# Attention values made two steps at a time, in a fused attention and feed-forward kernel

### What is the reference?

```python
xn = layernorm(x)                                    # x: [8, 4096, 1024]
q, k, v = split(xn @ w_qkv, 3); q = q * 64 ** -0.5   # 16 heads of 64
# query i sees keys j with i-255 <= j <= i
attn = softmax(where(mask, q @ k.T, -max)) @ v
h = silu(xn @ (w_gate / 127).T) * (xn @ (w_up / 127).T)   # int32 weights, 3072 hidden
y = x + attn @ w_out + h @ (w_down / 127).T
```

### What was edited?

The values of steps `k-4` and `k-3` are now both issued in each even step, instead of those of `k-3` in every step; in the stage behind, the last four are issued as two pairs. On VectorE the copy of the values' bank comes behind the recip and the maxima of its step instead of ahead of them. The transposed P gets three buffers instead of two.

```diff
-    probsT = A("probsT", [128, 2, 6, 128], BF16)
+    probsT = A("probsT", [128, 3, 6, 128], BF16)
...
-                                     probsT[:, K % 2, 3 * a + c, :],
+                                     probsT[:, K % 3, 3 * a + c, :],
...
                         scores(b, k)
                         if k >= 2:
                             transposes(b, k - 2)
-                        if k >= 3:
+                        if k >= 4 and k % 2 == 0:
+                            values(b, k - 4)
                             values(b, k - 3)
...
                             e.wait_ge(S["ac_pt"], NSTEP * b + NSTEP - 2 + gr)
                             if gr < 2:
                                 transposes(b, NSTEP - 2 + gr)
-                            values(b, NSTEP - 3 + gr)
+                            if gr != 1:
+                                values(b, NSTEP - 4 + gr)
+                                values(b, NSTEP - 3 + gr)
...
-                e.activation(out=probsT[:, K % 2, :, :],
+                e.activation(out=probsT[:, K % 3, :, :],
...
                         k = gr // 3
-                        if k >= 5 and k % 2 == 1:
-                            attn_copy(b, k - 5)
                         if k >= 1:
                             recips(b, k - 1)
                         mask_max(b, k)
+                        if k >= 5 and k % 2 == 1:
+                            attn_copy(b, k - 5)
```

### What did one profiled run look like?

The page is one execution under the profiler, slowest core; times in us unless marked ns, Lnnn a source line. Parts: engine busy times, 40 slices in busy tenths (PEclk is TensorE's granted clock), DMA queues, the critical chain, the costliest instruction groups (busy, mean ns, idle before and its releaser), DMA issues.

```text
span 1946.3 us, 26945 instructions; the slowest of 8 cores (1941.8 to 1946.3 us)
## 1 busy us (share of the span) xinstructions
PE 1740.8 (89%) x10688; PEld 897.9 (46%) x10688; DVE 890.0 (46%) x1946; ACT 716.1 (37%) x1669; POOL 512.9 (26%) x953
## 2 busy tenths in 40 slices
PE   5988899889998899988998889988899888998889
PEld 2444444444444444444444444444444444444444
DVE  3476323673146721576115761157602676026651
ACT  2344304552145521455124551245512454025540
POOL 5133201441024410234102341034310343103330
PEclk9999999999999999999999999999999999999999
DMA  9955672556626665356753567445582565915555
GB/s 188 166 98 98 118 164 44 109 109 123 137 44 119 109 126 123 61 104 118 133 105 74 101 112 146 89 87 104 103 156 71 91 116 98 162 54 88 95 91 118
DMA packets 67951, 211.90 MB, mean 109 GB/s; under 512 B 7664, under 2 KB 7792, under 8 KB 67312
## 3 DMA queue, kind: packets, MB, share of 16 engines
q0 software_dynamic: 44352, 159.40, 49.4%
q1 hardware_dynamic: 23472, 50.77, 8.7%
HBM read 352.75 MB, written 16.78 MB: 190 GB/s over the span
## 4 chain that ended last, share of the span: by engine, by line
PE 52%; DVE 28%; ACT 16%; issue 2%; DMA 1%; POOL 0%; SPq 0%
PE PG L284 11%; ACT eprobs L447 10%; PE PG L370 9%; PE PG L404 8%; DVE th L582 7%; DVE hT L587 7%; PE PG L288 6%; DVE attnT L528 4%; PE PS L404 4%; ACT th L482 4%; DVE negmax L512 4%; PE PG L424 3%; DVE PS L509 3%; ACT probsT L440 2%; PE PT L404 2%; PE PV L404 2%
## 5 line engine op out<-in xcount | busy, mean ns | idle before, releaser
L370 PE MATMUL PG<-xnT,ring 128*128 128x512 bf16 x3072 | 721.9, 385 | 0.0
L370 PEld LDWEIGHTS PG<-xnT,ring 128*128 128x128 bf16 x3072 | 294.2, 99 | 313.7 <-issue 19.3
L189 POOL DMA_DIRECT2D ring<-ws x288 | 163.1, 566 | 1011.9 <-PE PG L370 681.6
L447 ACT ACTIVATE eprobs<-PS,negmax 128x320 bf16<-128x320 f32 x512 | 265.1, 523 | 299.4 <-DVE negmax L512 299.4
L215 POOL TENSOR_SCALAR mprobs<-eprobs,recip 128x320 bf16<-128x320 bf16 x512 | 264.9, 525 | 362.2 <-DVE recip L520 362.1
L440 ACT ACTIVATE probsT<-PT 128x768 bf16<-128x768 bf16 x256 | 207.7, 811 | 272.2 <-PE PT L329 272.2
L339 PE MATMUL PV<-probsT,vring 128*128 128x128 bf16 x1536 | 129.4, 220 | 165.8 <-DVE attnT L528 165.8
L463 ACT ACTIVATE qz<-PG 64x512 bf16<-64x512 f32 x128 | 75.7, 592 | 464.2 <-PE PG L284 462.7
L512 DVE TENSOR_REDUCE negmax<-PS 128x1 f32<-128x320 f32 x512 | 227.0, 485 | 8.9
L582 DVE SCALAR_TENSOR_TENSOR th<-th,PG 128x512 f32<-128x512 f32 x192 | 130.6, 680 | 213.4 <-ACT th L482 213.4
L284 PE MATMUL PG<-xnT,wqk_sb 128*128 128x512 bf16 x1024 | 224.3, 381 | 1.3 <-ACT xnT L434 1.3
(11 more groups left out here) (59 smaller groups left out, 1208.0 us busy)
## 6 DMA issues: line engine op xcount, KB each, us to landing
ring<-ws POOLq DMA_DIRECT2D x288, 512.0 KB, 6.3
xs<-x SPq DMA_DIRECT2D x64, 256.0 KB, 5.1
y<-xs SPq DMA_DIRECT2D x64, 256.0 KB, 4.7
xs<-x SPq DMA_DIRECT2D x28, 512.0 KB, 4.5
wqk_sb<-wqk POOLq DMA_DIRECT2D x16, 256.0 KB, 12.9
x<-x SPq DMA_DIRECT2D x4, 512.0 KB, 8.4
wv_sb<-wv POOLq DMA_DIRECT2D x2, 1024.0 KB, 26.6
wo_sb<-wo POOLq DMA_DIRECT2D x2, 1024.0 KB, 53.9
```

What stands on the lines that cost most here:

```text
L370: m = e.matmul(P[bank], wpiece(n % RING)[:, w, d, :], xnT[:, d, :], start=(d == 0), stop=(d == 7))
L447: e.activation(out=eprobs[:, K % 2, a, :], in_=P[4 + a][:, 0:KW], func=AF.Exp, bias=negmax[:, K % 2, a:a + 1], accum_out=sums[:, K % 2, a: ...
```

### How fast was the old version?

| what | before |
| --- | --- |
| median of 3 runs (lowest to highest) | 1999.37 us (1946.78 to 2172.17) |
| profiled execution's own time | 1948.21 us |
| its span, slowest core | 1946.3 us |
| PE busy (matmul) | 1740.8 us, 89% |
| PEld, DVE, ACT, POOL busy | 897.9, 890.0, 716.1, 512.9 us |
| chain that ended last | PE 52%, DVE 28%, ACT 16% |

### What was expected?

TensorE sets the pace in the gate-and-up stage, waiting almost only for the copy of the values' bank. 1946.3 - 165.8 + 35 is about 1816 us, said as 1820, range 1785 to 1880; 0.93 faster by over 2%.

### What happened to the run time?

New time over old: 0.916, so faster.

The changed kernel takes 1784.0 us, the median of 4 runs (1783.45 to 1784.53), which is 0.916 of the time before, with a 95% interval of 0.914 to 0.918. The ratio leaves out the disturbed executions of the kernel before, which lift its own median to 1973.72 us. The profiled execution took 1783.45 us.

The account below looks back on a forecast made before the run.

Parts of the forecast that it names:

- The step that held: Gate-and-up stage: nearly all of the values' 165.8 us wait for VectorE's copy of their PSUM bank leaves the path.
- over 3 us of matmuls to hide in: Values pairs come one step after the copy that frees their bank, giving that copy over 3 us of matmuls.
- The step that held in kind and size: Scores wait for the previous step's exponentials where an hT product delays the mask: 0.35 us each fourth step, 22 us.
- a chain of 3.85 us: Scores to end of second exponential behind an hT product: mask begins 1.78 us after scores instead of 0.47; 3.85 us.
- an odd step of about 3.5 us: Length of an odd step without values: about 5.56 - 1.5 - 0.5 = 3.5 us, the 0.5 estimated for six products.
- 64 waits of 0.35 us: New waits of scores for exponentials, some 0.35 us in each fourth step, 64 times, 22 us.
- the allowance of 35 us: All waiting expected to come back on TensorE: 22 us of scores' waits plus later transposes and gate products, 35 us.
- later transposes and gate products: Further waits on TensorE, allowed for with the scores' 22 us within the 35 us.
- the copy's new place: On VectorE the recip and the maxima no longer stand behind the copy; no size given.
- The other way out that the forecast named: Score chain limits every second step: 1.2 us waits in 128 odd steps, near 1940 us; chance 0.05 within 2%.

### Why was the prediction right in its mechanism and too careful in one term?

The main cause of the outcome: TensorE no longer stands in front of the values for the copy of their PSUM bank. Before, that wait was 165.8 us in 112 waits; after, no such wait is in the trace, and the span fell by 164.7 us. One of these waits in the kernel before (start us, duration us; in brackets the idle time and its releaser):

```profile
884.76 0.51 PE L339 MATMUL PV<-probsT,vring 128*128 128x128 bf16 x6 [1.53 <-DVE attnT L528]
```

When the wait was put back with the values still made in pairs (the copy made one step later), it measured 263.0 us and the kernel took 2115.28 us, so it is the wait and not the pairing as such that the time follows.

The step that held: the 165.8 us would leave the path nearly whole, because the copy gets over 3 us of matmuls to hide in. They left it whole. The room is smaller than that in a step that has an hT product (VectorE's product that finishes a chunk of hidden values) ahead of the mask: there the copy ended at 811.59 us, 0.52 us before the values began.

The step that held in kind and size: a part would come back as scores that wait for the exponentials, where an hT product delays the mask. The forecast was a chain of 3.85 us from the scores to the second exponential's end, an odd step of about 3.5 us, and 22 us in all. Measured were 3.67 us (807.81 to 811.48), 3.31 us (807.81 to 811.12, to the next scores), and 19.4 us more of that wait. The forecast made its 22 us of 64 waits of 0.35 us; the trace has 79 waits more than before, of about 0.25 us. Moving each third chunk's hT product behind the maxima took the wait from 26.2 to 8.1 us and the kernel from 1784.0 to 1760.56 us, which shows the cause.

The step that failed was a size: the allowance of 35 us for all that would come back, 22 us of it for the scores and 13 us for later transposes and gate products. Nothing of those 13 came. The transposes waited 3.6 us less, no wait for hT appeared in front of the gate products, and TensorE's busy time fell by 14.9 us, a term that the forecast did not have. So 19.4 us came back and 18.5 us more were saved, about 1 us net instead of 35. That makes 34 us; with the rounding up from 1816 to 1820, and some 2 us by which the kernel's time is longer than its span, it is why 1784.0 us lies 36 us below the 1820 named as likeliest, and 1 us below the low end, 1785.

Much of the 14.9 us is the granted clock. Of the kernel before, the first wait of a block with the gate and up products behind it, and the windows around them (columns: stretch, length, busy time and count of PE, PEld, DVE, ACT and POOL, granted clock, DMA share, GB/s):

```profile
813.34 0.51 PE L339 MATMUL PV<-probsT,vring 128*128 128x128 bf16 x6 [2.08 <-DVE attnT L528]
813.68 4.44 PE L370 MATMUL PG<-xnT,ring 128*128 128x512 bf16 x12
```

```profile
810.00:812.00 2.00, 1.10 (x12) 0.63 (x10) 1.93 (x5) 1.75 (x5) 0.58 (x1) 1.00 1.02 203
812.00:814.00 2.00, 0.66 (x8) 0.51 (x9) 1.87 (x6) 0.10 (x1) 0.41 (x1) 0.96 0.34 35
814.00:816.00 2.00, 2.00 (x6) 0.69 (x5) 1.03 (x3) 1.13 (x4) 0.70 (x3) 0.50 0.95 184
816.00:818.00 2.00, 2.00 (x8) 0.79 (x7) 0.00 (x0) 0.00 (x0) 0.96 (x2) 0.68 0.25 47
```

After the wait (2.08 us, ended at 813.34) the clock was at 0.50, and the twelve gate and up products behind it took 4.44 us instead of the 2.75 us of other such groups. The mean clock was 0.991 before and 1.000 after; with the wait put back it was 0.952. A page of the Trainium skill, "TensorE: Matmul & The Clock Gate" (Part 1), has a table of two states, 1.2 GHz after idle time and 2.4 GHz when TensorE has been busy; the 0.50 and 1.00 of these windows, behind a wait, agree (0.96 and 0.68 are windows that hold some of both).

How much the clock gave back can be estimated. A mean of 0.991 over 1946.3 us is a loss of some 17 us, as much as the whole fall. The gate and up products show it in the rows of their group, which was busy 721.9 us before and 706.1 us after, 15.8 us less for the same 3072 products (count, busy us, mean ns):

```profile
L370 PE MATMUL PG<-xnT,ring 128*128 128x512 bf16 x3072 | 721.9, 385 | 0.0
...
L371 PE MATMUL PG<-xnT,ring 128*128 128x512 bf16 x3072 | 706.1, 379 | 0.0
```

The rest of the busy time moved both ways and cannot be read so finely: "Perfetto Trace Analysis" of the Trainium skill (the section on Tensor Engine instructions) says that the ends of matmuls are estimated. The account of before and after closes only with busy time and waits added up together.

The forecast named the copy's new place beside the pairing, that recip and maxima no longer stand behind it, and put no number on it. It is no detail. With pairing alone, the copy ahead of the maxima as before, the kernel took 1894.28 us, 54 us less than before by the spans (1946.3 to 1892.3): the values' wait was gone, but the scores waited 103.1 us for exponentials that came later. The move on top of it brought another 110.7 us. The move without pairing made the kernel slower, 2116.24 us, with the values' wait up to 281.1 us. So the two parts depend on each other: pairing gives the copy a step in which nobody waits for it, and only then can it go behind the maxima, whose exponentials the next scores wait for. The other way out that the forecast named, scores that wait in the odd steps and give the gain back, is what pairing alone came two thirds of the way to: 110.7 of 164.7 us. The third buffer of the transposed P was not tried by itself; the pairs need it, since the values of step `k-4` are read in the same step in which the transposed P of step `k-2` is written. No instruction of the kernel waits for one of these buffers to come free, so a third one takes no wait away by itself; that is read from the code and was not run.

### What carries over to other kernels?

Where an engine waits for a release (here a copy that frees a bank), look whether consumer and release stand in the same step; moving the consumer one step on can be worth the whole wait without any work less, as it was here (165.8 us). Then reorder the releasing engine by who is waited for next: the copy, now with a step of slack, belongs behind the maxima, and so does an hT product with slack, which was worth another 23 us here. Ask of each part of such a change what it does without the others; here one alone was a gain of 54 us, the other alone a loss of 168 us by the spans, and both together a gain of 165 us.

### What did the runs show of the hardware?

A single wait of TensorE of about 2 to 3 us could be followed by some 3 us at half the clock, in the middle of a stage in which it was otherwise busy; in the kernel before that was so at 813.34 us, behind a wait of 2.08 us. The length of the wait alone does not tell whether it happens. Behind a wait of 2.09 us two blocks earlier the clock stayed at 1.00 and the same twelve products took their usual time; with pairing alone, whose mean clock was 0.999, one wait of 1.72 us was followed by the slow clock (0.54 from 131 to 133 us). First the kernel before, then pairing alone:

```profile
337.49 0.51 PE L339 MATMUL PV<-probsT,vring 128*128 128x128 bf16 x6 [2.09 <-DVE attnT L528]
337.84 2.75 PE L370 MATMUL PG<-xnT,ring 128*128 128x512 bf16 x12
...
130.13 0.31 PE L313 MATMUL PS<-kring,qz 128*128 128x128 bf16 x2 [1.72 <-ACT eprobs L450]
...
132.37 3.85 PE L371 MATMUL PG<-xnT,ring 128*128 128x512 bf16 x12
```

In the trace of the kernel before, the drop came three times in the first block, not in the second, and once in each of the last six. What decides is open.

Where long waits came back, in the kernel with pairs and a late copy, TensorE's busy time rose from 1725.9 to 1816.9 us at a mean clock of 0.952. So 263.0 us of waiting and 91.0 us of busy time, less some 21 us of other waits that fell away, cost 331.7 us of span.
